# Product-key memory layer with attention and Mamba: two table heads become three, and attention's output rows share a buffer

### What is the reference?

```python
kv_scores, indices = _pk(x, Wq_pk, pk_keys)      # top 16 of 4096 per token and head
offsets = jnp.arange(HEADS, dtype=indices.dtype) * NUM_KV
ind = indices + offsets[None, None, :, None]
k = jnp.einsum('bnhk,bnhkd->bnhd', kv_scores, keys_table[ind])
v = jnp.einsum('bnhk,bnhkd->bnhd', kv_scores, values_table[ind])
sim = jnp.einsum('bihd,bjhd->bhij', q, k)
sim = jnp.where(causal, sim, neg)
attn = jax.nn.softmax(sim, axis=-1)
out = jnp.einsum('bhij,bjhd->bhid', attn, v)
out = out.transpose(0, 2, 1, 3).reshape(b, n, HEADS * DIM)
return out @ Wo
```

### Which lines change?

Three heads in place of two are done as whole tables from batch 1 on and five are gathered, so a batch has 20 units in place of 24. With five gathered heads the last pair of keys is a half pair. The numbers of steps for the dense lines are set for each batch (DENSE_REST is what a batch finishes of its own dense heads; DENSE_AT the units that it has for this). The routing's steps are spread in another way, and its large scratch buffer `look` is smaller. The attention's output row and its transpose lie in the probability buffers, and the experts' `comb` and `ymix` in norm buffers.

```diff
--- before.py
+++ after.py
@@ -46,11 +46,11 @@
 NEAR = TOPK // 2
 NEAR_OF = [NEAR // (a + 1) for a in range(NEAR)]
 NNEAR = sum(NEAR_OF)
-FARHEADS = 3
-
-
-
-DENSE = 2
+FARHEADS = 2
+
+
+
+DENSE = 3
 GATHER = HEADS - DENSE
 CHUNK = P
 CHUNKS = NKEY * NKEY // CHUNK
@@ -61,12 +61,14 @@
 DENSE_PREP = DENSE + TPB * DENSE + 1
 HEAD_STEPS = CHUNKS + 4
 DENSE_STEPS = DENSE_PREP + DENSE * HEAD_STEPS
-DENSE_AT = 6
-DENSE_REST = DENSE_STEPS * DENSE_AT // UNITS
+PREP_UNITS = 4
+DENSE_AT = [None, 7] + [5] * (B - 2)
+DENSE_REST = [None, 56, 38] + [33] * (B - 3)
 
 
 ROUTE_STEPS = 24
 NORM_STEPS = 3
+ROUTES_PREP = NORM_STEPS + ROUTE_STEPS // 2
 WEIGH_AT = [0.0, 0.15, 0.3, 0.45]
 TURN_AT = 0.2
 ATTEND_STEPS = HEADS + 5
@@ -156,8 +158,8 @@
         fval = sb("fval", [P, HEADS, TOPK])
         fpos = sb("fpos", [P, HEADS, TOPK], U32)
         fposf = bestf[:, 0:HEADS, :]
-        look = sb("look", [P, FARHEADS * NEAR * NCAND])
-        assert FARHEADS * NEAR * NCAND >= max(ROWS * NKEY, GATHER * NEAR * NNEAR)
+        look = sb("look", [P, ROWS * NKEY])
+        assert ROWS * NKEY >= max(FARHEADS * NEAR * NCAND, GATHER * NEAR * NNEAR)
         sim2 = look[:, 0:ROWS * NKEY].rearrange("p (r k) -> p r k", r=ROWS)
         cval2 = look[:, 0:HEADS * NCAND].rearrange("p (r k) -> p r k", r=HEADS)
         shift = sb("shift", [P, HEADS, TOPK])
@@ -185,8 +187,7 @@
 
         prob = sb("prob", [P, 2, S])
         probT = sb("probT", [P, 2, 4, P])
-        o_now = sb("o_now", [P, HEADS * D])
-        oT = sb("oT", [P, 4, P])
+        o_now, oT = prob[:, 0, :], probT[:, 0, :, :]
         negmax = sb("negmax", [P, 2])
         psum_row = sb("psum_row", [P, HEADS])
         qz = sb("qz", [P, HEADS, P])
@@ -229,8 +230,8 @@
         lidx = sb("lidx", [P, TPB, 8], U32)
         lidf = sb("lidf", [P, TPB, 8])
         tw = sb("tw", [P, 4, TPB])
-        comb = sb("comb", [P, 2, TPB, EXP])
-        ymix = sb("ymix", [P, TPB, D])
+        comb = NM["sq"][:, 0, :].rearrange("p (i j e) -> p i j e", i=2, j=TPB)
+        ymix = NM["xc"]
 
 
         half = [P, TILES // 2, D]
@@ -334,16 +335,22 @@
             return j * HEADS + hd if opening(b) else (b - 1) * UNITS + (UNITS0 + j * GATHER + hd)
 
         def slot_of(b, j, hd):
-            return (j * HEADS + hd if opening(b) else UNITS0 + j * GATHER + hd) % SLOTS
+            return unit(b, j, hd) % SLOTS
 
         def rows_in(b, j, hd):
 
-            if opening(b):
-                return 16 * TOPK * ((j * HEADS + hd) // SLOTS + 1)
-            return (b - 1) * (16 * TOPK * UNITS // SLOTS) + 16 * TOPK * ((UNITS0 + j * GATHER + hd) // SLOTS + 1)
+            return 16 * TOPK * (unit(b, j, hd) // SLOTS + 1)
+
+        def pairs(b):
+
+            return (heads(b) + 1) // 2
+
+        def pair_width(b, c):
+
+            return D * min(2, heads(b) - 2 * c)
 
         def pair(b, j, c):
-            return j * 4 + c if opening(b) else (b - 1) * (TPB * GATHER // 2) + (TPB * 4 + j * (GATHER // 2) + c)
+            return j * 4 + c if opening(b) else (b - 1) * TPB * pairs(b) + TPB * 4 + j * pairs(b) + c
 
         def passes(b, h):
 
@@ -428,12 +435,12 @@
                 for u in range(TPB * n):
                     j, hd = divmod(u, n)
                     chores = [(WEIGH_AT[q], lambda q=q: weigh(b, j, hd, q)) for q in range(len(WEIGH_AT))]
-                    if u > 0 and u % 2 == 0:
-                        of = (b, j, hd // 2 - 1) if hd > 0 else (b, j - 1, n // 2 - 1)
+                    if u > 0 and hd % 2 == 0:
+                        of = (b, j, hd // 2 - 1) if hd > 0 else (b, j - 1, pairs(b) - 1)
                         chores.append((TURN_AT, lambda: turn_kT(*of)))
                     chores.append((1.0, lambda: add_up(b, j, hd)))
                     weave(lines, u, chores)
-                turn_kT(b, TPB - 1, n // 2 - 1)
+                turn_kT(b, TPB - 1, pairs(b) - 1)
 
             def many(*stages):
                 for stage in stages:
@@ -465,37 +472,48 @@
             first_routes = many(route_norm(0, 1, TPB), *(route_tile(t) for t in range(1, TPB)), route_norm(1),
                                 *(route_tile(t) for t in range(TPB, 2 * TPB)))
             n_first = 2 * NORM_STEPS + (2 * TPB - 1) * ROUTE_STEPS
-            at = 22
+
+
+            n_routes = (TPB - 1) * ROUTE_STEPS + NORM_STEPS
+            at = 20
             batch(0, (first_tower(), paced(weights, UNITS0)),
                   (first_routes, evenly(n_first, at) + [0] * (UNITS0 - at)),
                   (many(route_norm(2), *(route_tile(t) for t in range(2 * TPB, 3 * TPB - 1))),
-                   [0] * at + evenly(NORM_STEPS + (TPB - 1) * ROUTE_STEPS, UNITS0 - at)),
-                  (dense(1, 0, DENSE_STEPS - DENSE_REST), [0] * at + evenly(DENSE_STEPS - DENSE_REST, UNITS0 - at)))
+                   [0] * at + evenly(ROUTES_PREP, PREP_UNITS) + evenly(n_routes - ROUTES_PREP, UNITS0 - at - PREP_UNITS)),
+                  (dense(1, 0, DENSE_STEPS - DENSE_REST[1]),
+                   [0] * at + evenly(DENSE_PREP, PREP_UNITS)
+                   + evenly(DENSE_STEPS - DENSE_REST[1] - DENSE_PREP, UNITS0 - at - PREP_UNITS)))
             load_wg(0)
             turn = lambda i: (ATTEND_STEPS, 22 + 6 * i)
             halves = [(SOFTPLUS_STEPS, 20), (NST + 2, 29)]
             weights = [turn(3), (GATES_STEPS, 28), *halves, turn(0), *halves,
                        (OUT_STEPS, 20), turn(1), (EXPERTS_STEPS, 30), turn(2)]
-            rest = evenly(DENSE_REST, DENSE_AT) + [0] * (UNITS - DENSE_AT)
-            begin = [0] * DENSE_AT + evenly(DENSE_STEPS - DENSE_REST, UNITS - DENSE_AT)
+
+            def dense_lines(b):
+                at, n = DENSE_AT[b], DENSE_STEPS - DENSE_REST[b + 1] - DENSE_PREP
+                return ((dense(b, DENSE_STEPS - DENSE_REST[b], DENSE_STEPS), evenly(DENSE_REST[b], at) + [0] * (UNITS - at)),
+                        (dense(b + 1, 0, DENSE_STEPS - DENSE_REST[b + 1]),
+                         [0] * at + evenly(DENSE_PREP, PREP_UNITS) + evenly(n, UNITS - at - PREP_UNITS)))
+
             for b in range(1, B - 2):
+                at = DENSE_AT[b]
                 batch(b, (tower(b), paced(weights, UNITS)),
-                      (routing(b), evenly(TPB * ROUTE_STEPS + NORM_STEPS, UNITS)),
-                      (dense(b, DENSE_STEPS - DENSE_REST, DENSE_STEPS), rest),
-                      (dense(b + 1, 0, DENSE_STEPS - DENSE_REST), begin))
+                      (routing(b), evenly(ROUTE_STEPS, at) + evenly(ROUTES_PREP, PREP_UNITS)
+                       + evenly(n_routes - ROUTES_PREP, UNITS - at - PREP_UNITS)),
+                      *dense_lines(b))
                 store(b - 1)
 
             b = B - 2
             batch(b, (tower(b), paced(weights, UNITS)),
-                  (route(B - 1, TPB - 1), evenly(ROUTE_STEPS, DENSE_AT) + [0] * (UNITS - DENSE_AT)),
-                  (dense(b, DENSE_STEPS - DENSE_REST, DENSE_STEPS), rest),
-                  (dense(b + 1, 0, DENSE_STEPS - DENSE_REST), begin))
+                  (route(B - 1, TPB - 1), evenly(ROUTE_STEPS, DENSE_AT[b]) + [0] * (UNITS - DENSE_AT[b])),
+                  *dense_lines(b))
             store(b - 1)
 
             last = attend(B - 1, TPB - 1, (ao_h, B * TPB - 1))
-            batch(B - 1, (tower(B - 1), paced(weights[:-1], (TPB - 1) * GATHER) + [5, 5, ATTEND_STEPS - 10] + [0] * 3),
-                  (dense(B - 1, DENSE_STEPS - DENSE_REST, DENSE_STEPS), rest),
-                  (last, [0] * (TPB - 1) * GATHER + [0, 0, 0, 2, 2, 0]))
+            batch(B - 1, (tower(B - 1), paced(weights[:-1], (TPB - 1) * GATHER) + [5, 5, ATTEND_STEPS - 10] + [0] * (GATHER - 3)),
+                  (dense(B - 1, DENSE_STEPS - DENSE_REST[B - 1], DENSE_STEPS),
+                   evenly(DENSE_REST[B - 1], DENSE_AT[B - 1]) + [0] * (UNITS - DENSE_AT[B - 1])),
+                  (last, [0] * (TPB - 1) * GATHER + [0] * (GATHER - 2) + [2, 2]))
             store(B - 2)
             for _ in many(last, mamba_experts(B - 1)):
                 pass
@@ -565,7 +583,7 @@
             with sp.Fori(0, B - 1) as d:
                 for g in range(per_batch):
                     sp.wait_ge(acc_ps, d * (PER_TAB * per_batch) + PER_TAB * (g + 1))
-                    swap = g * PER_TAB // CHUNKS % 2
+                    swap = (GATHER + g * PER_TAB // CHUNKS) % 2
 
                     for x in range(2):
                         at = D * ((x + swap) % 2)
@@ -623,14 +641,10 @@
                         bass.IndirectOffsetOnAxis(ap=ids_now[:, parity, c:c + 1], axis=0),
                     ).then_inc(landed[slot], 16)
 
-            for j in range(TPB):
-                pool.wait_ge(ids_ready, j + 1)
-                for hd in range(HEADS):
-                    fetch(unit(0, j, hd), slot_of(0, j, hd), j % 2, hd)
-            with pool.Fori(1, B) as b:
+            for b in range(B):
                 for j in range(TPB):
-                    pool.wait_ge(ids_ready, b * TPB + (j + 1))
-                    for hd in range(GATHER):
```

(31 more changed lines are left out.)

### What does the profiler show before the change?

One profiled execution on the slowest core, in us unless ns is written; L12 is line 12 of the kernel. 1 busy time (PEld: TensorE's weight loads), 2 busy tenths in 40 slices (PEclk: granted clock), 3 DMA queues, 4 the chain that ended last, 5 costly groups with the idle time before them and its releaser, 6 DMA issues.

```text
span 4808.4 us, 63620 instructions
## 1 busy us (share of the span) xinstructions
PE 3793.1 (79%) x18018; PEld 2394.0 (50%) x18229; DVE 2836.4 (59%) x10375; ACT 2397.9 (50%) x6614; POOL 3252.1 (68%) x3222
## 2 busy tenths in 40 slices
PE   4698889996889678976898578966897788856656
PEld 3344455463556445654465345644564455534523
DVE  4466676358754777458754975477745641353165
ACT  1345445573556446654565355644565455644321
POOL 1277675477777777777777777777777777777700
PEclk9899899997889789988999798978988898977776
DMA  1011111121222212221222122221222222211200
GB/s 25 17 52 49 47 50 45 43 75 48 53 59 73 56 51 60 73 61 45 60 71 65 49 56 60 74 55 50 62 72 60 54 62 72 59 49 51 59 1 1
DMA packets 240293, 255.34 MB, mean 53 GB/s; under 512 B 183521, under 2 KB 184193, under 8 KB 239938
## 3 DMA queue, kind: packets, MB, share of 16 engines
q0 software_dynamic: 102400, 209.92, 15.8%
q1 hardware_dynamic: 129090, 31.86, 3.0%
q10 hardware_dynamic: 8448, 9.44, 0.6%
HBM read 249.93 MB, written 1.05 MB: 52 GB/s over the span
## 4 chain that ended last, share of the span: by engine, by line
PE 33%; POOL 24%; DVE 23%; issue 10%; ACT 6%; DVEq 3%; DMA 0%; POOLq 0%; ACTq 0%
POOL rows L621 24%; PE bank L730 7%; DVE mwork L1774 4%; PE bank L697 4%; PE bank L685 4%; PE bank L823 3%; ACT rows L1106 3%; PE bank L813 3%; DVE mwork L1780 2%; DVE mwork L1771 2%; DVE xzg L1728 1%; PE bank L1015 1%; PE bank L865 1%; DVE look L1611 1%; PE bank L955 1%
## 5 line engine op out<-in xcount | busy, mean ns | idle before, releaser
L621 POOL DMA_INDIRECT rows<-in_kv_table,ids_now x3200 | 3231.8, 1010 | 1240.8 <-issue 978.6
L1106 ACT ACTIVATE rows<-rows,w_ring 128x128 f32<-128x128 f32 x3200 | 1005.4, 396 | 211.6 <-DMA rows<-in_kv_table,ids_now 210.0
L730 PEld LDWEIGHTS bank<-rows,idf 128*128 128x128 f32 x6400 | 779.2, 200 | 78.8 <-issue 64.3
L730 PE MATMUL bank<-rows,idf 128*128 128x128 f32 x6400 | 790.2, 284 | 18.0 <-ACT rows L1106 12.2
L823 PE MATMUL bank<-weight,tab 128*128 128x512 f32 x896 | 490.8, 631 | 0.6
L1674 DVE TENSOR_REDUCE negmax<-bank 128x1 f32<-128x128 f32 (+3 forms) x256 | 125.7, 491 | 549.2 <-PE bank L866 545.8
L813 PE MATMUL bank<-part,pick 128*128 128x512 bf16 x1231 | 379.5, 415 | 68.5 <-ACT weight L1164 52.8
L1113 ACT ACTIVATE k_now<-bank 128x64 f32<-128x64 f32 x200 | 44.8, 224 | 748.1 <-PE bank L730 748.1
L1258 ACT ACTIVATE mwork<-dt,negA 128x512 f32<-128x512 f32 x256 | 183.9, 720 | 462.3 <-DVE mwork L1774 386.0
L1164 ACT ACTIVATE weight<-bank 128x512 f32<-128x512 f32 x448 | 265.8, 593 | 237.8 <-PE bank L815 231.1
L955 PE MATMUL bank<-mwork,idf 128*128 128x512 f32 x512 | 315.0, 701 | 58.0 <-DVE mwork L1780 55.3
(11 more groups left out here) (306 smaller groups left out, 6078.8 us busy)
## 6 DMA issues: line engine op xcount, KB each, us to landing
rows<-in_kv_table,ids_now POOLq DMA_INDIRECT x3200
tab<-in_kv_table SPq DMA_DIRECT2D x448, 64.0 KB
mwork<-in_W_gT ACTq DMA_DIRECT2D x8, 1024.0 KB, 5.3
out<-h ACTq DMA_DIRECT2D x8, 128.0 KB, 2.0
xzg<-in_ids_by_feature SPq DMA_DIRECT2D x1, 512.0 KB, 3.6
eW<-in_L_ffn_W SPq DMA_DIRECT2D x2, 256.0 KB
wqpk<-in_L_ffn_Wq_pk SPq DMA_DIRECT2D x2, 128.0 KB
wq<-in_L_ffn_Wq SPq DMA_DIRECT2D x2, 128.0 KB
```

Source lines behind the costliest of these rows:

```text
L621: pool.indirect_dma_start(rows[:, slot, k, :], None, A["kv_table"], bass.IndirectOffsetOnAxis(ap=ids_now[:, parity, c:c + 1], axis=0),).th ...
L730: last = mm(bank[0][:, 0:2 * D], idf[:], rows[:, slot_of(b, j, hd), k, :], start=(k == 0), stop=(k == TOPK - 1))
L1106: last = ac(rows[:, slot, k, :], rows[:, slot, k, :], ACT.Copy, scale=w_ring[:, t % RING, c:c + 1])
```

### What were the times without the change?

| what | before |
| --- | --- |
| time, median of 3 | 4812.89 us |
| the profiled execution, its own time / its span | 4810.3 / 4808.4 us |
| PE, POOL, DVE, ACT busy (share of the span) | 79%, 68%, 59%, 50% |
| gathers: first and last start | 201.6 and 4558.5 us |
| dense heads: first and last table matmul start | 777.0 and 4189.4 us |
| one steady batch (2116.17 to 2634.67 us), busy: PE, POOL, DVE, ACT | 412.85, 393.97, 342.25, 279.40 us |
| in it, the matmuls that spread the ranks of two dense heads | 13.1 us |
| in it, what turns similarities and values of two dense heads | 2.2 and 1.1 us |
| in the last batch (4155 to 4558 us, 403 us of it): PE busy, granted clock | 274.54 us, 0.77 |
| chain that ended last, by engine | PE 33%, POOL 24%, DVE 23%, issue 10%, ACT 6% |

### What did the forecast say?

Gathers bound the kernel before from batch 1 on; TensorE would become the bound. From 4813 us, 11 off batches 1 to 6, 80 off the last and 13 added in batch 0 gave about 4735 us, range 4640 to 4850.

### Faster or slower?

Change in run time: +1.1%.

| what | before | after |
| --- | --- | --- |
| time, median | 4811.55 us | 4865.94 us |
| after / before, 95% interval | | 1.0113 [1.0097, 1.0130] |
| span of the profiled execution | 4808.4 us | 4861.6 us |
| PE, POOL, DVE, ACT busy (share of the span) | 79%, 68%, 59%, 50% | 83%, 57%, 59%, 52% |

The account below looks back on a forecast made before the run.

Parts of the forecast that it names:

- most of the 86 us a batch would come back: Batches 1 to 6: 64 fewer gathers save 86 us of GpSimd a batch, mostly returning as TensorE work.
- a steady batch as TensorE's work plus 8% of idle time, 511 to 515 us: Steady batches: 475 us of TensorE work and 8% idle, about 515 us; batches 2 to 6 near 511 each.
- the 475 taken: TensorE's work in a steady batch: 475 us, under the 496 floor, as a busier TensorE may get more clock.
- The 8%: TensorE's waits in a steady batch, taken from 600 to 900 us, where it was 92% busy at 0.96.
- busier TensorE may be granted more: Steady batches: TensorE's granted clock may rise from 0.88; at 600 to 900 us it was 0.96.
- 83 were added at the old durations: Steady batch: third table head costs TensorE some 98 us, dropped gathered head returns 15; 413 to about 496 us.
- save 11 us: Batches 1 to 6 together: 3,100 us after the change against 3,111 before.
- The 7 us for spreading ranks and the turns: Part of the third table head's some 98 us on TensorE a batch: 7 us for these two.
- 13 us of loss: Batch 0, five dense steps more and already TensorE's: no gain, up to 15 us of loss; 13 in the sum.
- 80 us of gain: Last batch: little on TensorE (33 dense steps), stays with the gathers, saves about 80 us.
- the shared buffers are not on the path: Attention's smaller shared buffers: waits inside one stage only, nothing seen on the path.
- The named way to the slower side: Batches 1 to 6: clock stays 0.88, VectorE and ScalarE waits keep their share; 540 us each, near 4,880; slower 0.18.

Follow-up runs that it names:

- a run with 120: Changed kernel with 60 dense steps, not 33, in a batch's first 8 units, not 5 (last batch 46 in 6): 4911.9 us, 1.0210.

### Why was the prediction wrong?

**The main cause.** Taking the gathers away as the bound brought little, and the third table head's own work cost more than that. With 13 of 16 gathers from batch 1 on and nothing else changed, the kernel before took 4628.9 us (one run), 183 us less: TensorE and VectorE lay close behind GpSimd. The head puts its work on both and on ScalarE. With its matmuls and ScalarE's passes on 64 of 512 columns and VectorE's one-hot rows left out, the changed kernel took 4701.6 us, 164 us less than its 4865.9; that is a lower bound, as some 36 of 82 us of the head's chunk matmuls in a batch were still there. The 73 us between 4701.6 and 4628.9 lie mostly in batches 0, 1, 2 and 6. They hold what was left of the head and the cost of the new order of the steps (batch 1 took 553.3 us with 142 steps of table heads in it, and 515.8 in a run with 120), less the rows of the sixth head, which are no longer summed; these parts aren't separated. So 183 gained, and 164 and 73 given: 54 us slower.

**Right: the gathers held the kernel before, TensorE would take over, and most of the 86 us a batch would come back.** In batch 3 of the kernel before, GpSimd was busy for 394 of 519 us, issued for 117 and waited for TensorE for 9. GpSimd's share of the last chain fell from 24% to 1%, TensorE's rose from 33% to 58%, and in batch 3 of the changed kernel the gathers wait 85 us for TensorE.

**Wrong, and the step that failed: a steady batch as TensorE's work plus 8% of idle time, 511 to 515 us.** It was 526 to 532 us. TensorE was busy for 448 us in batch 3, less than the 475 taken, but idle for 77 us and not 40. The 8% came from a stretch of batch 0 that has no Mamba scan. Cut by its 20 units, batch 3 has four stages: the third head's table chunks (units 1 to 5, 118.7 us), the first Mamba scan with the one-hot rows (6 to 9, 132.1 us), the next stretch with the second scan (10 to 15, 146.5 us) and one in which the next batch's table chunks are packed (16 to 20, 128.5 us). In the second of them VectorE is 88% busy and TensorE 60% (80 us of 132): more than 50 us of the 77 are in this one stage. VectorE's added work wasn't in the sum at all. With the one-hot rows of the third head left out this stage fell from 132.1 to 122.7 us, VectorE's busy time by the same 10, and the kernel took 4814.4 us in place of 4865.9. A bound had to be taken for each stage, then added: the busiest engine of each stage had 112.9, 116.4, 133.9 and 121.9 us, 485 in all, and the batch measured (526 us) is that and 8% of idle time. This is worked out after the fact, from the busy times of the changed kernel. One engine's total over the batch hides the stage in which it has to wait.

**Also not in the sum: ScalarE.** With TensorE's part of the third head cut small alone the kernel took 4835.3 us, with VectorE's alone 4814.4, and with ScalarE's and both of these 4701.6. The two single cuts make 82 of the 164 us; the rest comes with ScalarE's two passes over each chunk or from cutting all three together. Which of these isn't separated.

**Right in mechanism, wrong in place: "busier TensorE may be granted more".** In the three stages other than the first scan's the granted clock rose to 0.97 to 0.99, from 0.86 to 0.92. In that of the first scan it stayed low (0.80 before, 0.77 after). Table matmuls of 128x512 took 599 ns in place of 627. So the rise is part of why TensorE's busy time grew by only 36 us a batch where 83 were added at the old durations.

**Mis-sized terms.** Against the kernel before, batches 1 to 6 together were to save 11 us and lost 91; these 102 us are most of the 131 by which the total was missed. Of them 28 come from the time before: all six were taken at the 518.5 us of one steady batch, 3,111 us, and took 3,083, as batches 1 and 6 are shorter (508.0 and 499.5). Batch 1, with 142 steps for 83, was put at 545 us and took 553. Batches 2 to 6 were put near 511 each, 2,555 in all, though the working beside it came to 515 a batch; they took 2,621, as batches 2 (535.4) and 3 to 5 were long and 6 (498.1) short. The 7 us for spreading ranks and the turns are 8 by their own rows (half of 13.1, 2.2 and 1.1). Batch 0 stood in the sum with 13 us of loss and lost 18.7. The last batch was put at 80 us of gain and gained 56.6: 64 gathers at 1.35 us are 86, but TensorE was busy for 335 of its 427 us, and the gathers of this batch waited 24.9 us for it where they waited 0.3 before.

**Right: the shared buffers are not on the path.** The kernel before with the four shared buffers and nothing else of the change took 4811.7 us beside 4811.1.

**The named way to the slower side came true in size, not in cause.** That was 4,880 us, from a clock that stays at 0.88 and waits on VectorE and ScalarE that keep their share. The clock rose to 0.91 to 0.93 over a steady batch and TensorE was busy for 448 us in place of 496; but its idle time was 77 us, 15% of the batch, where 540 us leave 44 for it. That the two came out near each other is luck.

### What carries over to other kernels?

When the leading engine of a long loop, into which several lines of work are woven, is relieved, cut the loop into its stages and ask of each which engine is second: the gain ends there, and it can be measured ahead by leaving out part of the leading engine's work and adding nothing. Work that moves to other engines must be priced on all of them (here a table head cost TensorE, VectorE and ScalarE), in the stage in which it will lie. A schedule that is full in one stage is not mended by moving steps to the stage in which one engine idles, if another is full there: with more of the table heads' steps put into the first scan's stretch, where TensorE idled, the one-hot rows fell into the next one, and the changed kernel became 46 us slower.

### What did the hardware show that was not expected?

Less TensorE work can bring little time, as the clock goes down with it. With the second table head's chunk matmuls on 64 of 512 columns (one for the keys in place of three), the mean granted clock of the stretch of a batch in which most of them lie went from 0.99 to 0.72, a mix of the levels of 2.4 and 1.2 GHz, although TensorE still had an instruction running for 108 of 123 us; an untouched matmul of 64x512 went from 614 to 855 ns. The stretch fell from 128.5 to 123.4 us only, with 38 us less in the cut matmuls, 19 us more in the others and 9 us more of idle time. For the third head, the smaller cut (table matmuls alone, clock 0.92 in the stretch where they lie) made the kernel faster (4807.0 us) than the larger cut that contains it (4835.3 us, clock 0.73). So a run in which matmuls are made small shows a lower bound of what they cost, not their cost. The Trainium skill, page "TensorE: Matmul & The Clock Gate", section "What's actually happening", says that the array's clock is gated by how busy it has been and knows two states, half and full rate. The clock records of the runs here agree as to the two states: they hold 1.0 and 0.5 and nothing between.
